# Tokens routed to the experts in two halves of eight tiles, each half with expert blocks of its own

## The diff under test

The 16 tiles are split into two halves of 8, and every layer's tables of rows and of results into two, one for each half; each half has 23 blocks, so a layer has 46. The first half's norm, turn, logits, choice and slots are put into the attention's pipeline: statistics and roots for four tiles at a time, norms in pairs on GpSimd, turns in pairs on PE with copies on ScalarE in steps 12, 13, 16 and 17, logits and choice in step 18, ranks and slots in step 19 (the attention's last tile is done with in step 23 at the latest). GpSimd sends the first half's 16 indirect DMAs as soon as its slots are there. The second half is normed, chosen and given slots after the attention; GpSimd sends four of its DMAs then, and one behind the result scatter of each of the first 12 blocks. The first half's results are loaded in block 30's turn and added to x within the blocks; after the last block only the second half's are loaded. In layer 3 the attention begins with the first half's tiles while the second half's results are still awaited, and the experts' weights are turned in three groups: two experts ahead of the second half's tiles, two behind its logits, four behind its ranks.

```diff
-EXPERTS, BLOCKS = 8, 39
...
+EXPERTS, HALF, HBLOCKS = 8, 8, 23
+BLOCKS = 2 * HBLOCKS
...
-        rows2 = nc.dram_tensor("expert_rows2", (BLOCKS * P, ROW), F32, kind="Internal").ap()
-        rows3 = nc.dram_tensor("expert_rows3", (BLOCKS * P, ROW), F32, kind="Internal").ap()
-        results2 = nc.dram_tensor("expert_results2", (2 * TILES * P + BLOCKS * P, DIM), F32, kind="Internal").ap()
-        results3 = nc.dram_tensor("expert_results3", (2 * TILES * P + BLOCKS * P, DIM), F32, kind="Internal").ap()
+        def dram(name, rows, wide):
+            return nc.dram_tensor(name, (rows, wide), F32, kind="Internal").ap()
+        expert_rows = [[dram(f"expert_rows{L}{h}", HBLOCKS * P, ROW) for h in range(2)] for L in (2, 3)]
+        expert_results = [[dram(f"expert_results{L}{h}", 2 * HALF * P + HBLOCKS * P, DIM) for h in range(2)] for L in (2, 3)]
...
-                    pool.wait_ge(roots_ready, A.L - 1)
+                    pool.wait_ge(roots_ready, 1 if A.L == 2 else 2 if i.t < HALF else 3)
...
-            tile_steps(pool, body, 2)
+                step = route_step(at)
+                if step in (1, 5):
+                    quad_roots(pool, BLOCK[A.L], step // 4)
+                if step in (1, 2, 5, 6):
+                    norm_pair(pool, BLOCK[A.L], (1, 2, 5, 6).index(step))
+            tile_steps(pool, body, ATT_DEPTH)
...
-                    combine(dve, BLOCK[2])
-                    norm_roots(dve, 0, done=(roots_ready, 2))
+                    norm_roots(dve, 0, done=(roots_ready, 2), tiles=range(HALF))
...
             if A.multi:
+                if A.L == 3:
+                    combine(dve, BLOCK[2], (2, 3))
+                    for t in range(HALF, TILES):
+                        ins = dve.bn_stats(stats[:, 0, t, :], x[:, t, :])
+                    linked_ln(dve, ins)
+                    norm_roots(dve, 0, done=(roots_ready, 3), tiles=range(HALF, TILES))
                 heads_vector(dve, A)
...
+                step = route_step(at)
+                if step in (1, 5):
+                    aggregate_quad(dve, BLOCK[A.L], step // 4)
+                if step == 8:
+                    choose_experts(dve, BLOCK[A.L], 0)
+                if step == 9:
+                    place_rows(dve, BLOCK[A.L], 0)
             tile_steps(dve, body, ATT_DEPTH)
...
+        def route_step(at):
+
+            return i.t if (i := at(10)) is not None else None
...
                     copy_probs(i, 1)
+                step = route_step(at)
+                if step in (2, 3, 6, 7):
+                    copy_pair(act, BLOCK[A.L], (2, 3, 6, 7).index(step))
+                if step == 8:
+                    copy_logits(act, BLOCK[A.L], 0)
+                if step == 9:
+                    choice_weights(act, BLOCK[A.L], 0)
...
+                step = route_step(at)
+                if step in (2, 3, 6, 7):
+                    pe.wait_ge(v_copied, A.base + min(step + 9, TILES))
+                    turn_pair(pe, BLOCK[A.L], (2, 3, 6, 7).index(step))
+                if step == 8:
+                    pe.wait_ge(v_copied, A.base + TILES)
+                    route_logits(pe, BLOCK[A.L], 0)
+                if step == 9:
+                    rank_rows(pe, BLOCK[A.L], 0)
...
+        def aggregate_quad(dve, B, q):
+            dve.wait_ge(x_stats, 16 * B.layer + 4 * q + 4)
+            for t in range(4 * q, 4 * q + 4):
+                ins = dve.bn_aggr(moments[:, 0, t, :], stats[:, 0, t, :])
+            ins.then_inc(quad_aggregated, 1)
+
+        def quad_roots(pool, B, q):
+            some = slice(4 * q, 4 * q + 4)
+            pool.wait_ge(half_cleared, 1)
+            pool.wait_ge(quad_aggregated, 2 * B.n + q + 1)
+            pool.tensor_scalar(quad_var[:, :], moments[:, 0, some, 1], EPS, None, ALU.add).then_inc(quad_var_ready, 1)
+            pool.wait_ge(quad_var_ready, 2 * B.n + q + 1)
+            pool.tensor_tensor(rstd[:, 0, some], quad_var[:, :], minus_half[:, :], ALU.pow).then_inc(quad_rooted, 1)
+            pool.wait_ge(quad_rooted, 2 * B.n + q + 1)
+
+        def norm_pair(eng, B, p):
+            for t in range(2 * p, 2 * p + 2):
+                ins = eng.tensor_scalar(xn_all[:, t, :], x[:, t, :], moments[:, 0, t, 0:1], rstd[:, 0, t:t + 1],
+                                        ALU.subtract, ALU.mult)
+            ins.then_inc(pair_normed, 1)
...
+        def pair_bank(p):
+
+            return ps[:, 7, 256:512] if p < 4 or p % 2 else ps[:, 4, 256:512]
+
+        def turn_pair(pe, B, p):
+            pe.wait_ge(pair_normed, 8 * B.n + p + 1)
+            lag = 1 if p < 5 else 2
+            if 8 * B.n + p + 1 - lag > 0:
+                pe.wait_ge(pair_copied, 8 * B.n + p + 1 - lag)
+            for j in range(2):
+                last = pe.transpose(pair_bank(p)[:, P * j:P * j + P], xn_all[:, 2 * p + j, :], ident)
+            last.then_inc(pair_turned, 1)
+
+        def copy_pair(act, B, p):
+            act.wait_ge(pair_turned, 8 * B.n + p + 1)
+            act.copy(xT[:, 2 * p:2 * p + 2, :], pair_bank(p).rearrange("p (t q) -> p t q", q=P)).then_inc(pair_copied, 1)
+
+        def route_logits(pe, B, h):
+            pe.wait_ge(pair_copied, 8 * B.n + 4 * h + 4)
+            for j in range(HALF):
+                last = pe.matmul(ps[:, 7, 384 + 16 * j:400 + 16 * j], xT[:, HALF * h + j, :], gate_w[:, B.layer - 1, :], start=True, stop=True)
+            last.then_inc(logits_done, 1)
...
+        def choose_experts(dve, B, h):
+            E, some = EXPERTS, half_tiles(h)
+            dve.wait_ge(logits_copied, 2 * B.n + h + 2)
+            for t in range(HALF * h, HALF * h + HALF):
                 ins = dve.max(best[:, t, :], logit[:, t, 0:E])
...
+            if B.layer == 2:
+                dve.tensor_tensor(rmax[:, some], best[:, some, 0], best[:, some, 1], ALU.subtract).then_inc(route_asked, 1)
+            for t in range(HALF * h, HALF * h + HALF):
                 ins = dve.max_index(besti[:, t, :], best[:, t, :], logit[:, t, 0:E])
...
-                ins = dve.tensor_tensor(hits[:, k, :, :], number, wide(bestf[:, :, k], E), ALU.is_equal)
-            linked(ins)
...
+                ins = dve.tensor_tensor(hits[:, k, some, :], number, wide_half(bestf[:, some, k], E), ALU.is_equal)
+            linked_route(dve, ins)
+            dve.tensor_tensor(counted[:, HALF * E * h:HALF * E * (h + 1)].rearrange("p (t e) -> p t e", e=E),
+                              hits[:, 0, some, :], hits[:, 1, some, :], ALU.add).then_inc(hits_ready, 1)
...
+        def rank_rows(pe, B, h):
+
+            wide = HALF * EXPERTS
+            pe.wait_ge(logits_copied, 2 * B.n + h + 2)
+            pe.wait_ge(hits_ready, 2 * B.n + h + 1)
+            pe.matmul(ps[:, 7, 256:256 + wide], ones[:, :], counted[:, wide * h:wide * h + wide], start=True, stop=True)
+            pe.matmul(ps[:, 7, 256 + wide:256 + 2 * wide], above, counted[:, wide * h:wide * h + wide], start=True, stop=True).then_inc(ranked, 1)
...
+        def place_rows(dve, B, h):
...
+            dve.wait_ge(ranked, 2 * B.n + h + 1)
+            total = ps[:, 7, 256:256 + wide].rearrange("p (t e) -> p t e", e=E)
+            before = ps[:, 7, 256 + wide:256 + 2 * wide].rearrange("p (t e) -> p t e", e=E)
...
+            for step in (1, 2, 4):
...
-                linked(dve.tensor_tensor(runs[:, 1 - src, step:TILES, :], runs[:, src, step:TILES, :],
-                                         runs[:, src, 0:TILES - step, :], ALU.add))
+                linked(dve.tensor_tensor(runs[:, 1 - src, step:HALF, :], runs[:, src, step:HALF, :],
+                                         runs[:, src, 0:HALF - step, :], ALU.add))
...
-                ins = dve.tensor_tensor(hit_pos[:, k, :, :], hits[:, k, :, :], place, ALU.mult)
+                ins = dve.tensor_tensor(hit_pos[:, k, some, :], hits[:, k, some, :], place, ALU.mult)
             linked(ins)
-            linked(dve.tensor_reduce(slot_f[:, :, :], hit_pos[:, :, :, :], AX.X, ALU.add))
-            dve.tensor_copy(slot[:, :, :], slot_f[:, :, :]).then_inc(slots_ready, 1)
...
+            dve.wait_ge(rows_numbered, 1)
+            dve.tensor_copy(sent_note[:, some, :, 0], bestf[:, some, 0:2])
+            linked(dve.tensor_copy(sent_note[:, some, :, 1], wk[:, some, 0:2]))
+            dve.tensor_copy(slot[:, :, some], slot_f[:, :, some]).then_inc(slots_ready, 1)
+            mine = slice(HBLOCKS * h, HBLOCKS * h + HBLOCKS)
+            linked(dve.tensor_tensor(beyond[:, :, :], iota.unsqueeze(2).broadcast_to([P, HBLOCKS, E]),
+                                     ends.unsqueeze(1).broadcast_to([P, HBLOCKS, E]), ALU.is_ge))
+            linked(dve.tensor_reduce(owner_f[:, mine], beyond[:, :, :], AX.X, ALU.add))
+            linked(dve.tensor_scalar(owner_f[:, mine], owner_f[:, mine], float(E - 1), None, ALU.min))
+            dve.tensor_copy(owner[:, mine], owner_f[0:1, mine]).then_inc(owners_ready, 1)
...
+        def blocks_vector(dve, B):
+            W = B.wide
+            dve.wait_ge(x_stats, 16 * (B.layer + 1))
```

(154 more changed lines are left out.)

163 lines of the change are left out of this document (69 added, 94 removed).

## The program it belongs to

```python
# layer 2 (layer 3: scores xt @ Wg.T, weights = the two scores, hidden width 352)
logits = xt @ w_gate
top_logits, sel = jax.lax.top_k(logits, 2)
probs = jax.nn.softmax(top_logits, axis=-1)
h = jax.nn.silu(jnp.einsum('td,edh->eth', xt, w1)) * jnp.einsum('td,edh->eth', xt, w3)   # width 256
y = jnp.einsum('eth,ehd->etd', h, w2)
out = jnp.einsum('ktd,tk->td', y[sel.T, t_idx[None, :], :], probs)

x = x + jnp.tanh(g_xattn[L]) * attention_L(_layernorm(x), ctx_768, ...)
x = x + jnp.tanh(g_ffn[L]) * experts_L(_layernorm(x), ...)
```

## Where the time went without the edit

| | us |
|---|---|
| median of 3 runs | 852.32 (851.9 to 852.62) |
| the profiled execution's own time | 853.84 |
| its span in the profile | 851.8 |
| mean granted TensorE clock in it | 0.823 of full speed |
| PE busy | 597.6 (70%) |
| VectorE busy | 535.2 (63%) |
| ScalarE busy | 365.6 (43%) |
| GpSimd busy | 268.3 (31%) |

### Its profile

The page is one execution under the profiler, slowest core; times in us unless marked ns, Lnnn a source line. Parts: engine busy times, 40 slices in busy tenths (PEclk is TensorE's granted clock), DMA queues, the critical chain, the costliest instruction groups (busy, mean ns, idle before and its releaser), DMA issues.

```text
span 851.8 us, 17907 instructions
## 1 busy us (share of the span) xinstructions
PE 597.6 (70%) x5443; PEld 469.6 (55%) x5446; DVE 535.2 (63%) x2033; ACT 365.6 (43%) x944; POOL 268.3 (31%) x306
## 2 busy tenths in 40 slices
PE   0962748867999996998500399915998561399990
PEld 0750327756999983776400288813776451188870
DVE  4888976888777774899550166644899550155553
ACT  0656847832444433766100155503766131144440
POOL 4602730000000004442037355534442027434442
PEclk9985857978999995999755599965999755599995
DMA  5125032000000000000001222250000052222215
GB/s 151 27 74 222 1 104 62 2 7 10 23 18 18 18 0 1 3 3 3 1 20 54 60 72 75 61 165 1 3 3 2 2 136 89 59 55 62 62 39 157
DMA packets 47754, 40.94 MB, mean 48 GB/s; under 512 B 12350, under 2 KB 42332, under 8 KB 47420
## 3 DMA queue, kind: packets, MB, share of 16 engines
q1 hardware_dynamic: 43132, 30.41, 12.6%
q0 software_dynamic: 4544, 9.54, 3.4%
HBM read 23.95 MB, written 15.98 MB: 47 GB/s over the span
## 4 chain that ended last, share of the span: by engine, by line
PE 56%; DVE 17%; POOL 8%; issue 6%; ACT 3%; DMA 3%; SPq 0%; DVEq 0%; ACTq 0%; POOLq 0%
PE ps L1522 10%; POOL expert_rows L1591 7%; PE ps L1092 7%; PE ps L1532 5%; PE ps L696 5%; PE ps L706 3%; PE ps L1542 2%; PE ps L717 2%; PE ps L742 2%; PE ps L712 2%; PE ps L1111 2%; PE ps L1109 2%; PE ps L1110 2%; PE ps L747 2%; DMA x_split<-expert_results 2%
## 5 line engine op out<-in xcount | busy, mean ns | idle before, releaser
L1596 POOL DMA_INDIRECT expert_results<-space,b_to x78 | 74.7, 957 | 105.6 <-DVE b_to L1403 100.8
L1522 PE MATMUL ps<-w_block,space 128*128 x312 | 98.9, 440 | 0.0
L566 POOL TENSOR_SCALAR xn<-x,moments,rstd 128x128 f32<-128x128 f32 x32 | 25.4, 795 | 221.4 <-DVE rstd L557 220.0
L1249 DVE SCALAR_TENSOR_TENSOR x<-ps,ew,x 128x128 f32<-128x128 f32 x272 | 76.4, 343 | 28.2 <-PE ps L1092 25.1
L1591 POOL DMA_INDIRECT expert_rows<-sent,slot x64 | 61.7, 964 | 101.7 <-DVE slot L1385 82.9
L1506 PE MATMUL ps<-const,space 128*128 128x128 f32 x78 | 22.7, 292 | 80.5 <-DMA space<-expert_rows 79.2
L1407 DVE TENSOR_TENSOR space<-sg,ps 128x256 f32<-128x256 f32 (+1 forms) x78 | 36.8, 471 | 67.4 <-ACT sg L1462 65.2
L1092 PE MATMUL ps<-w_dn,space 128*128 128x128 f32 x544 | 73.2, 282 | 4.6 <-DVE space L1265 4.5
L1092 PEld LDWEIGHTS ps<-w_dn,space 128*128 128x128 f32 x544 | 69.1, 193 | 10.3 <-DVE space L1265 5.4
L1398 DVE SCALAR_TENSOR_TENSOR b_pick<-space,owner_f 128x4 f32<-128x4 f32 x78 | 16.7, 214 | 86.1 <-DMA space<-expert_rows 86.1
L1144 ACT ACTIVATE space<-ps 128x512 f32<-128x512 f32 x64 | 38.3, 598 | 58.3 <-PE ps L1111 57.9
(11 more groups left out here) (274 smaller groups left out, 1544.5 us busy)
## 6 DMA issues: line engine op xcount, KB each, us to landing
expert_rows<-w_block SPq DMA_DIRECT2D x2, 2632.5 KB, 10.9
space<-expert_rows SPq DMA_DIRECT2D x78, 67.5 KB, 1.9
x_split<-expert_results SPq DMA_DIRECT2D x16, 256.0 KB, 4.9
w_block<-in_L_ffn_w_dram SPq DMA_DIRECT2D x2, 1024.0 KB, 7.1
space<-in_L_ffn_w_dram SPq DMA_DIRECT2D x32, 64.0 KB, 1.8
space<-in_L_ffn_W_dram SPq DMA_DIRECT2D x32, 64.0 KB, 2.3
space<-in_L_ffn_W_dram SPq DMA_DIRECT2D x8, 176.0 KB, 2.7
expert_results<-space,b_to POOLq DMA_INDIRECT x78
```

Of the source, the lines that this page charges most:

```text
L1249: last = dve.scalar_tensor_tensor(x[:, t, :], ps[:, BANK_Y[g % 2], P * j:P * j + P], ew[:, t, bass.ds(n.n, 1)], x[:, t, :], ALU.mult, ALU.add)
L1522: last = pe.matmul(ps[:, bank[s % 2], 0:W], b_xT[:, s % 2, :], w_up[:, bass.ds(expert[s], 1), W * k:W * k + W].rearrange("p a n -> p (a n) ...
L1596: pool.indirect_dma_start(B.results, to, b_y[:, b % 4, :], None).then_inc(y_stored[b % 4], 16)
```

## Timing with the edit

New time over old: 0.9584, so faster.

The changed kernel takes 815.58 us (median of 4 runs, 810.73 to 821.62) against 852.11 us before: ratio 0.9584, 95% interval 0.9514 to 0.9655, that is 36.5 us less. The profiled execution took 815.3 us; its span is 813.4 us against 851.8, 38.4 us less, at a mean granted clock of 0.874 (0.823 before).

A forecast was written before the change was run, and what follows sets the result against it. The prediction saw routing and GpSimd scatters waiting in a row between attention and blocks. Its terms, -68 + 29 + 10 - 14 = -43 us, gave 809 us, range 795 to 830.

The forecast's parts named there:

- 32 scatters of GpSimd on the path of each layer: Between attention and blocks: scatters take 42 us in layer 2, 1.26 us each, PE idle; layer 3 repeats the pattern.
- From attention to first product, layer 2: Routing plus scatters, 70 us, become 22 us of exposed second-half routing, the first half's scatters running beside it: 48 us less.
- Seven more blocks per layer: Block stages of layers 2 and 3: added blocks at 1.85 us and 2.36 us each, +29 us together.
- GpSimd as the slower partner in layer 2: Layer 2's blocks: two indirect DMAs (2.5 us) for each of 12 blocks of 1.85 us, ring of four results, +5 us.
- The attention's delay: Attention's last steps, per layer: 11 us for the first half's routing on VectorE, 3 us for extra turns, norms and copies.
- The turns of the experts' weights in layer 3: Before layer 3's blocks: PE work and weight waits, formerly hidden behind scatters, lie partly on the path, +5 us.
- The boundary between the layers: The 29 us between layers lose half the load and adds, and the attention's fill overlaps the rest: -10 us.
- The end: After layer 3's blocks: the last load of results and its adds get shorter, -4 us.
- The strongest case to the other side: First half's routing stalls attention for its 26 us chain per layer (+30 us), turns wholly exposed (+16 us): 855 us.

## Review

### Why the prediction was right, and which terms of it missed

The forecast was 809 us (795 to 830), faster; the kernel takes 815.6 us instead of 852.1.

The main cause, 32 scatters of GpSimd on the path of each layer, was named and is shown. Before, every layer had 42 us in which GpSimd issued 32 indirect DMAs at 1.26 us and PE and VectorE did nothing. In the changed kernel 16 of them run beside the attention's drain and the routing of the other half, 4 just ahead of the blocks and 12 between them. With all 32 put back between routing and blocks, and nothing else undone, the kernel took 889.4 us in one run: their new place is worth 73.9 us. The rest of the change costs 37 us of that again (889.4 against 852.1; 39 against the 850.5 that the kernel before took beside that run), which leaves the measured 36.5.

Point by point, from the trace's span (38.4 us less):

- From attention to first product, layer 2: predicted 48 us less, measured 49.9. The size is right, and in part by luck: the forecast took the routing of the second half (22 us) for what stays exposed and the first half's scatters for covered by it, but the two ended nearly together, and the scatters last. The first product follows the first half's slots by 28 us, for 16 scatters (20.2 us), 2.3 us until the last has landed, 1.7 us of load and the first block's work; VectorE, with the second half's slots at 446.6, was ready 0.9 us ahead of that product. With the first half's choice moved behind the attention the product came 28.2 us behind the slots again, 10.8 us later, and the kernel took 834.0 us.
- Seven more blocks per layer: predicted 29 us, right. With 12 blocks that hold no token left out the kernel took 792.4 us, and their two stages were 25.0 us shorter: 1.75 us for a block of layer 2, 2.4 for one of layer 3. PE is busy all of the time in layer 3's stage and but for the wait of the next point in layer 2's, so a block that holds no token costs what a full one does.
- GpSimd as the slower partner in layer 2: predicted 5 us, measured 6.6. In each of the first 12 blocks GpSimd has two DMAs of 1.26 us against 1.81 us of PE; with the scatters out of the blocks the steps from the first product to the last took 81.4 us instead of 88.0. In layer 3, where a block takes 2.29 us, nothing was counted and hardly anything is lost: 102.9 us, and 102.6 with the scatters out of the blocks.
- The attention's delay: predicted 14 us a layer, measured 13.6 and 10.1; the sum is right and its parts are not. I had put 11 us on VectorE's choice and 3 on turns, norms and copies. With the choice taken out of layer 2's attention it was 88.1 us long, against 94.5 with it and 80.9 before: the choice costs 6.4 us there, the rest 7.2. For the rest the trace names a wait: GpSimd computes roots and norms ahead of the key spread of the next tile, and waits 2.9 us for VectorE's moments first, which made 8.15 us of one step of 4.4. The steps with the first half's roots, norms and turns are 6.6 us longer in all; no run took GpSimd's part alone away, so this cause is read from the trace and not shown.
- The turns of the experts' weights in layer 3: predicted 5 us on the path, measured 12.7. This is the step that failed, the mechanism named and the term mis-sized. Without the loads of the last four experts the kernel took 802.4 us, and layer 3's first product came at 676.0 instead of 688.6. The forecast put PE's turns and their waits for weights "partly" on the path without adding up how long they run. Only two experts fit into the buffer, so each load begins when the expert two ahead of it is turned, and the last four experts come in two rounds of load, turn and copy. That chain had run under 42 us of scatters; in the new order it is the longest of the branches that meet at the first block, and the row loads queue behind the weight loads. It could be read from the kernel before: its last turn of layer 3 (the row below) ended 41 us behind the attention's last statistics (668.6), while the forecast left 31 us from there to the first product. In the changed kernel it ended 32 us behind them, and the product came at 39.

```profile
708.88 0.85 PE L1484 MATMUL ps<-const,space 128*128 128x128 f32 x3
```

- The boundary between the layers: predicted 10 us less, measured 11.5. With VectorE's sums of the second half put back ahead of the first half's roots, the attention's first maximum came 4.3 us later, so 4 us come from beginning with the half that is ready and, by difference, 7 from the shorter load and adds. The 4 us did not reach the blocks: layer 3's first product came 0.4 us later, as the weights hold it. The total settles nothing: the median was 5.5 us higher (821.1), the profiled executions are equal (815.4 and 815.3 us).
- The end: predicted 4 us less, measured 1.3. The last load got shorter (4.2 us instead of 6.1), but the four tiles of GpSimd, which were loaded first and added behind VectorE's back, are now loaded last: 3.44 us for its eight adds, against 1.83 for eight of VectorE's, and only then the last store.

The two misses in layer 3 and at the end (8 and 3 us) less the smaller delay of layer 3's attention (4) and what the other terms gave beyond the forecast (2) make up the 4.6 us between the forecast sum of 43 and the span's 38.4: the total is as close as it is because misses of both signs met. The strongest case to the other side, the attention stalled for the full chain of 26 us and all turns exposed (16 us more than forecast), did not come about: inside the attention's drain the choice cost 6.4 us, and the weights cost 7.7 us more than forecast.

### What to carry to other kernels

When a serial stage on one engine is cut in two so that one half runs beside other work, write down every branch that ended under it before: here the weight loads needed 13 us more than was left. A fixed size that covers the worst case (23 blocks where 20 are filled) is paid in full on each cut, here 23 us of the kernel's time. And small work given to an engine with idle time can still lengthen a pipeline when it stands ahead of what the next tile waits for, as the rows of the attention suggest.

### What the runs showed of the hardware

VectorE and GpSimd slow each other down on some pairs of instructions. In the kernel with the sums first, one of VectorE's instructions for the roots, with two SBUF inputs, takes 0.17 us while GpSimd is idle, and 0.90 us while GpSimd spreads the keys; rows of VectorE and of GpSimd:

```profile
558.78 0.17 DVE L588 SCALAR_TENSOR_TENSOR nr_t<-nr_t,rstd 128x8 f32<-128x8 f32 x1
559.38 0.90 DVE L588 SCALAR_TENSOR_TENSOR nr_t<-nr_t,rstd 128x8 f32<-128x8 f32 x1
```

```profile
559.21 1.05 POOL L400 TENSOR_TENSOR kx<-kT,const 128x512 f32<-128x512 f32 x1 [0.89 <-ACT kT L654]
```

In the changed kernel GpSimd's norm takes 1.07 us while VectorE adds two SBUF tiles (547.6 to 552.7), and 0.79 us while VectorE is idle:

```profile
548.29 1.07 POOL L598 TENSOR_SCALAR xn<-x,moments,rstd 128x128 f32<-128x128 f32 x1
...
564.89 0.79 POOL L598 TENSOR_SCALAR xn<-x,moments,rstd 128x128 f32<-128x128 f32 x1 [0.23 <-PE ps L768]
```

The Trainium skill, GPSIMD Engine Reference, section "1. Specifications", says that GpSimd's interfaces to SBUF are shared with VectorE, with contention when a VectorE instruction has two SBUF inputs; both pairs of rows agree. Not every pair shows it: GpSimd's spread of the keys took 1.04 us beside the same adds and without them. The indirect DMAs on GpSimd did not show it: 0.96 us each, with VectorE idle and with VectorE busy.

The granted clock set the price of the turns. Windows with a granted clock of their own, of the changed kernel and of the kernel without the late loads:

```profile
668.00:682.00 14.00, 8.30 (x36) 6.59 (x36) 3.01 (x15) 3.73 (x10) 3.82 (x4) 0.50 0.64 159
```

```profile
665.00:670.00 5.00, 4.69 (x42) 4.06 (x40) 3.74 (x23) 4.33 (x12) 2.86 (x3) 1.00 0.18 55
```

Where PE waited for loads between the turns it stood at 0.50 (1.2 GHz), and six turns took 1.43 us; where it had worked nearly without a pause it was granted 1.00 (2.4 GHz), and six took 0.80 us. With the three turns that follow, an expert took 2.1 us at the lower clock and 1.1 at the higher. At most 4 of the 12.7 us of the late loads are this (an estimate: four experts at about 1 us each); no run separates it.
